# A decoder layer on one core: the order of eight small steps that share one PSUM bank is changed in cross attention

**Profiler page.** One profiled execution on the slowest core, in us unless ns is written; L12 is line 12 of the kernel. 1 busy time (PEld: TensorE's weight loads), 2 busy tenths in 40 slices (PEclk: granted clock), 3 DMA queues, 4 the chain that ended last, 5 costly groups with the idle time before them and its releaser, 6 DMA issues. The chain is left out here.

```text
span 1747.2 us, 46425 instructions
## 1 busy us (share of the span) xinstructions
PE 1558.6 (89%) x17664; PEld 1189.4 (68%) x17664; DVE 1122.0 (64%) x2617; ACT 900.2 (52%) x2175; POOL 755.4 (43%) x916
## 2 busy tenths in 40 slices
PE   4899999996899999999999999848999999999991
PEld 2577777774466666666666666527888888898891
DVE  5566666664788788778878888843444444444443
ACT  2245444544366666666666666623444444444444
POOL 6334344431676555776577657630212212212112
PEclk9899999998799999999999999968999999999996
DMA  6666666753555555555455555347767767767745
GB/s 175 182 185 190 190 189 183 193 159 67 161 150 140 142 144 138 158 154 145 137 164 151 148 137 159 105 154 253 273 225 254 275 221 259 275 216 264 276 132 178
DMA packets 205509, 318.93 MB, mean 183 GB/s; under 512 B 61000, under 2 KB 174056, under 8 KB 205288
## 3 DMA queue, kind: packets, MB, share of 16 engines
q1 hardware_dynamic: 182696, 248.71, 47.1%
q0 software_dynamic: 21504, 66.19, 12.5%
q10 hardware_dynamic: 1088, 1.07, 0.2%
HBM read 224.52 MB, written 91.03 MB: 181 GB/s over the span
## 5 line engine op out<-in xcount | busy, mean ns | idle before, releaser
L1169 DVE TENSOR_REDUCE cross_mx<-cross_bank_max 112x2 f32<-112x750 f32 x512 | 461.6, 933 | 121.9 <-PE cross_bank_max L1286 119.9
L987 ACT ACTIVATE cross_probs<-cross_bank_score 125x448 f32<-125x448 f32 x768 | 406.2, 545 | 233.9 <-PE cross_bank_score L1276 231.1
L1461 POOL DMA_INDIRECT acc<-experts_y,experts_dest_i x64 | 99.2, 1550 | 439.8 <-ACT experts_y L1498 369.5
L1276 PE MATMUL cross_bank_score<-cqst,ckst 97*125 97x448 f16 x768 | 282.2, 369 | 6.3 <-ACT cross_probs L987 2.4
L1538 DVE TENSOR_TENSOR experts_hid<-experts_bank_h,experts_gated 128x256 f32<-128x256 f32 (+1 forms) x288 | 113.6, 395 | 258.9 <-ACT experts_gated L1487 255.8
L1286 PE MATMUL cross_bank_max<-ckst,cqst 96*112 96x375 f16 x1024 | 256.3, 333 | 16.1 <-DVE cross_mx L1169 11.5
L1570 PE MATMUL experts_bank_h<-experts_x_hi,experts_w_more 128*128 128x256 f16 (+1 forms) x1536 | 234.0, 264 | 0.0
L1302 PE MATMUL cross_bank_out<-cross_probs,cross_val 125*32 125x112 f32 x6144 | 200.4, 263 | 0.1
L1570 PE MATMUL experts_bank_h<-experts_x_lo,experts_w_more 128*128 128x256 f16 (+1 forms) x768 | 196.4, 264 | 0.0
L1487 ACT ACTIVATE experts_gated<-experts_bank_h 128x256 f32<-128x256 f32 (+1 forms) x288 | 103.4, 359 | 164.6 <-PE experts_bank_h L1570 160.4
L1302 PEld LDWEIGHTS cross_bank_out<-cross_probs,cross_val 125*32 125x32 f32 x6144 | 139.6, 110 | 60.3 <-issue 42.7
(11 more groups left out here) (241 smaller groups left out, 3039.9 us busy)
## 6 DMA issues: line engine op xcount, KB each, us to landing
experts_w_more<-w_halves SPq DMA_DIRECT2D x24, 3072.0 KB, 12.2
w<-w_halves SPq DMA_DIRECT2D x12, 3072.0 KB, 12.7
cross_ew<-in_experts POOLq DMA_DIRECT2D x32, 768.0 KB, 5.5
w_halves<-cross_ew_half POOLq DMA_DIRECT2D x32, 768.0 KB
ckst<-cross_k SPq DMA_DIRECT2D x96, 187.5 KB
cross_v<-front_v SPq DMA_DIRECT2D x24, 531.2 KB
cross_val<-cross_v SPq DMA_DIRECT2D x32, 398.4 KB
front_src<-in_ctx_t SPq DMA_DIRECT2D x24, 500.0 KB, 8.8
```

What stands on the lines that cost most here:

```text
L987: nc.scalar.activation(probs[:, e % PROBS], bank_score[e % 2][0:SC, 0:4 * T], ACT.Exp, scale=CROSS_SCALE).then_inc(probs_ready, 1)
L1169: nc.vector.tensor_reduce(mx[:, b % nb, 2 * n:2 * n + 2], bank_max[n % 2][0:T, :, 0:S], AX.X, ALU.max).then_inc(max_read, 1)
L1276: nc.tensor.matmul(bank_score[e % 2][0:SC, 0:pair_w], kst[:, p, g, k * SC:(k + 1) * SC], qst[:, p, g, :], start=True, stop=True).then_inc( ...
```

**Old kernel.**

| what | value |
|---|---|
| median of 3 runs | 1746.88 us (1746.82 to 1750.58) |
| the profiled execution's own time | 1748.98 us |
| its span | 1747.2 us |
| TensorE busy | 1558.6 us, 89% |
| VectorE busy | 1122.0 us, 64% |
| ScalarE busy | 900.2 us, 52% |
| GpSimd busy | 755.4 us, 43% |
| 600 to 1040 us: waits of the turned output's read for the step bank | once a turn, 20 turns |
| 800 to 850 us, busy: TensorE, VectorE, ScalarE | 46.45, 42.58, 33.22 us of 50, granted clock 1.00 |

**Task.**

```python
# cross attention, 16 heads, each with two branches of 8 columns
a1 = jax.nn.softmax(logits_1, axis=-1)
a2 = jax.nn.softmax(logits_2, axis=-1)
diff_weights = a1 - lam * a2
attn_output = jnp.einsum('bhts,bhsd->bhtd', diff_weights, v) * (1.0 - LAMBDA_INIT)
output = attn_output.transpose(0, 2, 1, 3).reshape(B, T, D) @ out_proj_weight.T + out_proj_bias
# around it
x = _layernorm(x + cross_attention(x, ctx_1024))
scores = x.reshape(-1, 256) @ gate_w.T       # 8 experts, top 2, sparse mixer
```

**Patch.** The steps on the shared bank get another order and other parts; the readers follow. LayerNorm's aggregation moves from part 15 to 18, its output from 20 to 23; the turned output and its gate scores go to the following turn; routing moves behind the gate scores by five parts, and the place of the routed rows by one. The load of x gets a function of its own and is issued after the row of maxima of the first half.

```diff
-STEP_AT = {"score": (0, -2), "row1": (3, 0), "out1": (7, -1), "heads": (11, -1), "proj": (13, -1),
-           "row0": (15, 1), "out0": (18, 0), "turn": (22, -1)}
-READ_AT = {"score": (1, -2), "row1": (4, 0), "out1": (8, -1), "heads": (12, -1), "proj": (14, -1),
-           "row0": (16, 1), "out0": (19, 0), "turn": (23, -1)}
+STEP_AT = {"turn": (1, -2), "row1": (3, 0), "score": (5, -2), "out1": (8, -1), "heads": (12, -1),
+           "row0": (14, 1), "proj": (16, -1), "out0": (20, 0)}
+READ_AT = {"turn": (2, -2), "row1": (4, 0), "score": (6, -2), "out1": (9, -1), "heads": (13, -1),
+           "row0": (15, 1), "proj": (17, -1), "out0": (21, 0)}
 EVACUATE_AT = ((14, 0), (2, -1))
-AGGREGATE_AT, NORMALISE_AT = 15, 20
-RANK_AT = 5
+AGGREGATE_AT, NORMALISE_AT = 18, 23
+RANK_AT = 6
+ROUTE_FROM, WEIGH_AT, PLACE_FROM = 7, 16, PARTS + 6
...
+                def load_x(b):
                     wait(sp, x_bias_ready, b - nb + 1)
-                    sp.dma_start(x_in[:, p], x1[bass.ts(b, T), :]).then_inc(x_loaded[p], 16)
+                    sp.dma_start(x_in[:, b % nb], x1[bass.ts(b, T), :]).then_inc(x_loaded[b % nb], 16)
...
                         row(c + 1, 0)
+                    if on(c + lead + 1):
+                        load_x(c + lead + 1)
...
-                        for name in ("row1", "heads", "row0", "turn", "score"):
+                        for name in ("turn", "row1", "score", "heads", "row0"):
...
-                        if e == 11 and n is not None:
+                        if e == WEIGH_AT and n is not None:
...
-                        n = ended_group(c - 1)
-                        if n is not None:
-                            route(n, e)
-                        n = ended_group(c - 2)
-                        if n is not None:
-                            route(n, PARTS + e)
+                        for turn in (1, 2):
+                            n, at = ended_group(c - turn), e + PARTS * (turn - 1)
+                            if n is not None:
+                                route(n, at - ROUTE_FROM + 2 if at < PLACE_FROM else at - PLACE_FROM + PARTS + 5)
```

**Predicted.** The prediction took TensorE to bound cross attention, about 22 us a turn. Waits of 1.36 us less a new 0.6 us gave about 0.8 us a turn, times 32, 25 us: 1721 us, 8 times in 10 between 1705 and 1740.

**After the run.** New time over old: 0.9966, so close to no change.

The changed kernel takes 1742.59 us (median of 19 runs, 1728.81 to 1748.43) against 1747.19 us for the kernel before (20 runs, 1743.97 to 1753.00). The ratio is 0.9966, 95% interval 0.9953 to 0.9979: 0.34% less time, some 6 us, where 26 us were forecast. The profiled execution took 1742.25 us, its span is 1740.5 us.

The account below looks back on a forecast made before the run.

Parts of the forecast that it names:

- TensorE sets the pace, and 1.36 us of waits a turn can be had: Cross attention: the other engines wait for TensorE; its waits for projection's read, heads and maximum's bank are 27.1 us in twenty turns.
- The turned maxima of part 3 wait some 0.6 us for ScalarE, which comes from an evacuation: Part 3: the LayerNorm output's read, behind the exponential and a 0.54 us evacuation, holds the bank; new wait some 0.6 us.
- TensorE's wait for the heads, 0.2 us, stays or shrinks: Cross attention: the 0.2 us a turn at the heads stays or shrinks; nothing was set back for the rest of it.
- About 0.8 us a turn: Cross-attention turn: net gain of about 0.8 us, from 1.36 us of waits removed less the new wait of 0.6 us.
- Times 32; LayerNorm, routing and the loads move within slack: Whole stage: 0.8 us a turn times 32 gives 25 us; moving LayerNorm, routing and loads was taken to cost nothing.

**Why the prediction was wrong: the plain turn was right, and what else the change moved was called slack.**

The forecast was 1721 us, 1705 to 1740 us, and 1742.59 us came.

- *TensorE sets the pace, and 1.36 us of waits a turn can be had.* Nearly right. The 17.0 us in twenty turns behind the projection's read vanished, and so did the wait for a maximum's bank in the plain turns. But 1.36 us is a mean that holds the routing turns too; a plain turn had 1.21 us.
- *The turned maxima of part 3 wait some 0.6 us for ScalarE, which comes from an evacuation.* Right in kind, too large: TensorE waits there for 0.24 us in a plain turn.
- *TensorE's wait for the heads, 0.2 us, stays or shrinks.* It stayed, 0.18 us before and 0.20 us now in a plain turn, 5.7 us in twenty turns after 4.1; but the sum of 1.36 us counts it among what is gained.
- *About 0.8 us a turn.* Right for the plain turn: 21.5 us became 20.65. It was partly luck: the new wait was taken 0.36 us too large, and the gain 0.2 us too large for the heads and 0.15 us for the mean. The waits of a plain turn fell from 1.21 to 0.44 us.
- *Times 32; LayerNorm, routing and the loads move within slack.* This is the step that failed. The plain turn was multiplied by all turns, and two things that the change moved along had no slack left.

The main cause: of 27 us that the plain turn promises over 31 turns, all but 3.4 us were given back, 12.6 us in the turns in which VectorE routes a group and 11.2 us in five turns in which one small transfer came late.

Routing first. The gate scores come five parts later, so the operations that weigh the choices slid behind the second normalisation, where the last maximum of the turn waits, and beside a subtraction of GpSimd. Three products of 112x128 took 997 ns in the mean, 281 ns before. The Trainium skill, in SBUF — State Buffer, section "SBUF: two separate sides", states that VectorE and GpSimd share a pair of ports, which an operation of VectorE with two SBUF inputs or one of GpSimd holds for its whole length, while the other is blocked. The trace agrees: a product of 1.20 us began 0.10 us after GpSimd's subtraction and ended 0.15 us after it, at 842.55. The turns in which a group is ranked grew to 27.6, 24.8, 23.9 and 24.6 us, from 22.6, 22.6, 22.7 and 21.8; the last of them also holds 1.5 us of wait for the transfer told below. With those operations moved to parts 10 to 15 of the following turn, the products took 277 ns and the kernel 0.9908 of the time before, instead of 0.9966. That run moved the operations away from the maximum and from the subtraction at once, so how the 0.58% divides between them is open. Nor did all of the 12.6 us come back: with the late transfer repaired too, the routing turns stood 13.4 us above the plain length, against 20.6 us in the changed kernel and 8.0 us before. A slow clock in one of them is some 1.8 us of that (an estimate, turn 9 less turn 17); the rest is not explained.

Then the row of turned maxima, 3.5 KB, without which no score of the next batch can start. From its issue to the moment TensorE wants it there were 5.3 to 5.4 us before and are 6.5 to 6.7 us now in a plain turn, so it has more time. But it now stands closer behind larger transfers. The load of the values, 398 KB in the same queue, left 4.5 us ahead of it in the median before (1.9 to 6.3) and 3.0 us now (0.4 to 5.3). GpSimd's store of the weights, 768 KB, left at least 3.4 us ahead of it before, from the fourth batch on; now it leaves within 1.9 us of it, ahead or behind, in all six turns in which TensorE waited for the row (and in some in which it did not), as GpSimd waits for a LayerNorm statistic that comes three parts later. The row landed after 6.1 us in the median and 9.5 us at worst, instead of 4.7 and 6.1 us. The 6.7 us cover the median, not the worst; in the profiled execution six turns stalled, by 0.7 to 2.5 us. With the values issued behind the row, and the routing moved, the kernel took 0.9852 of the time before; with nearly all traffic of the weights left out instead, 0.9864. In the kernel before, leaving that traffic out gave 0.16%. The Trainium skill, in DMA: Bandwidth & Descriptors, section "Queues, rings and completion order", states that each ring is worked through in order, and that an engine takes turns between the rings it has work for. That fits both runs: the values stand in the row's own queue, the weights in another that takes its turns.

Some of the loss was the clock. The changed kernel was granted 0.93, 0.97, 0.98 and 0.95 in four windows of 50 us in which the kernel before had 1.00, and matmuls behind a stall of 2.54 us took 0.58 instead of 0.35 us. The turn with that stall was 5.05 us longer than a plain one: half of it is the stall, and slow matmuls follow it. One routing turn of 27.63 us took 25.13 us with the weights' traffic left out and the clock at full level, after the same wait for the maximum.

So 1721 us was about the time of this order without its side effects: with both repaired the kernel takes 1724.80 us, beside 1748.58 us for the kernel before on the same chip.

**What to carry to other kernels.**

A gain read from the plain turn holds for the plain turns only: list the turns that do more, and price what the change moves there. A small transfer on the critical path should be issued ahead of the large ones that nobody awaits yet, in its own queue above all; when its issue is moved, look at what now stands just in front of it, not only at how much earlier it is. When an order tightens a loop, the engine that was nearly full (here 16 maxima of 0.93 us a turn of 20.65) loses the slack in which its occasional work ran unseen.

**What the runs showed of the hardware.**

- A transfer of 3.5 KB took 2.1 to 9.5 us from issue to landing in one kernel, and 1.6 to 5.0 us with the weights' traffic nearly gone. With a load of 398 KB issued 2.8 us ahead of it in the same queue (median, 0.8 to 4.5) it took 6.1 us in the median, with that load issued behind it 3.3 us; both kernels had the routing later.
- A product of 112x128 in float32 on VectorE took 0.28 us in the kernel before and up to 1.2 us beside a subtraction on GpSimd of 1.15 us.
- In the changed kernel matmuls went slow, at 1.2 GHz, right behind two stalls of TensorE of 1.68 and 2.54 us, 2.5 us behind one of 1.74 us, and once more 8 us behind the first of them; with six routing steps moved later, 2.5 us behind one of 1.90 us; with the values' load moved too, 3.6 us behind one of 0.94 us. But stalls of 1.26 to 1.69 us elsewhere in the changed kernel left them at 2.4 GHz, and so did two of 1.68 us with most of the weights' traffic left out. With that traffic out and the routing moved, they went slow in one turn that held no stall of over 1 us. What decides it stays open here.
